# The VectorE order of a graph-aggregation and attention kernel: setup step behind the third ranking, rankings spaced wider and spread to the last tile

### What does this kernel compute?

```python
# block 1 (b: batch)
scores = where(adj != 0, -arange(N), -inf)
vals, idx = top_k(scores, 25)
feats = where(valid, X[idx], -inf)            # gather of 25 rows per row
agg = feats.max(axis=2)
agg = where(degree <= 25, maximum(agg, 0), agg)
x = x + relu(concat([X, agg]) @ W + b)        # X = layernorm(x)
# block 2
sx = layernorm(x) @ hl_w + hl_b               # 4 heads x 32
q, k, v = sx @ wq, sx @ wk, sx @ wv           # 4 query sets (experts) per head
att = softmax(q @ k.T * sqrt(32) + causal)
out = att @ v
mixed = sum_e(out_e * softmax(out @ gate_w + gate_b)_e)
f = layernorm(mixed + resid)
h = layernorm(fc2(relu(fc1(f))) + f)
x = x + h * softmax(h @ fgate_w)              # per head
```

### What does the change do?

In the model times that sort the stages, the ranking of tile g stood at 8 + 10.6 g for the first twenty tiles and then 15 tiles ahead of the gathers, every 31.3. Now the first three are 10.6 apart, the next ones up to tile 15 are 13.5 apart, and those of tiles 16 to 63 are spread evenly so that the last stands shortly ahead of its gather (36.5 apart). The steps within one ranking are 1.4 apart instead of 1.15 for tiles 3 to 14. VectorE's setup becomes a stage of its own at model time 46, which is inside the ranking of tile 3, instead of following the ranking of tile 0. The adjacency loads follow the rankings.

```diff
--- before.py
+++ after.py
@@ -92,9 +92,14 @@
     COL_US = 0.00335
     RANK = 2 * ROUNDS + 2
     AGG = 5
-    rank_time = [max(8 + 10.6 * g, gathered(g - IDX + 1) + 8) for g in range(TILES)]
+
+    AHEAD = IDX - 1
+    rank_time = [8 + 10.6 * min(g, 2) + 13.5 * max(0, min(g, AHEAD) - 2) for g in range(TILES)]
+    for g in range(AHEAD + 1, TILES):
+        rank_time[g] = rank_time[AHEAD] + (gathered(TILES - 3) - 8 - rank_time[AHEAD]) * (g - AHEAD) / (TILES - 1 - AHEAD)
+    at(46, "setup", 0)
     for g in range(TILES):
-        step = 1.15 if rank_time[g] == 8 + 10.6 * g else 3.2
+        step = 1.15 if g < 3 else 1.4 if g < AHEAD else 3.2
         at(max(0.0, rank_time[g - 2] + 1.3) if g >= 2 else 0.1 * g, "adj_load", g)
         for s in range(RANK):
             at(rank_time[g] + step * s, "rank", g, s)
@@ -967,7 +972,9 @@
                 return small.unsqueeze(len(small.shape)).broadcast_to(like)
 
             for kind, k, *more in ORDER:
-                if kind == "pre_stat":
+                if kind == "setup":
+                    setup()
+                elif kind == "pre_stat":
                     dve.wait_ge(x_in, 16 * (k + 1))
                     moments(xa, stats, mv, T, pre_dve, 3 * k)
                 elif kind == "pre_nm":
@@ -993,8 +1000,6 @@
                     elif s == RANK - 1:
                         dve.tensor_scalar(floor[:, k % IDX:k % IDX + 1], top[:, k % IDX, TOP:TOP + 1], 0.0, NEG,
                                           ALU.is_gt, ALU.mult).then_inc(floor_dve, 1)
-                        if k == 0:
-                            setup()
                     elif what == 0:
                         dve.max(eight, score[:, :]).then_inc(rank_dve, 1)
                     else:
```

### Where does the old version spend its time?

One profiled execution on the slowest core, in us unless ns is written; L12 is line 12 of the kernel. 1 busy time (PEld: TensorE's weight loads), 2 busy tenths in 40 slices (PEclk: granted clock), 3 DMA queues, 4 the chain that ended last, 5 costly groups with the idle time before them and its releaser, 6 DMA issues.

```text
span 2726.5 us, 33920 instructions
## 1 busy us (share of the span) xinstructions
PE 2003.3 (73%) x10858; PEld 1022.5 (38%) x10858; DVE 1873.8 (69%) x2739; ACT 1680.6 (62%) x3928; POOL 1616.6 (59%) x1632
## 2 busy tenths in 40 slices
PE   0013857776788787878887788887888788878985
PEld 0002423333444444334443434443444444444432
DVE  6998868775878687867777677867656465645442
ACT  0003636664777667766686666766777577867873
POOL 6675577777776776666564766655776676700000
PEclk9999757986888878988898888987899788988987
DMA  4446564666666646565644656645566456622210
GB/s 94 90 101 147 123 134 103 131 118 133 132 133 134 127 112 141 119 142 127 126 103 105 141 125 127 131 102 109 110 128 132 90 113 126 120 72 65 67 33 19
DMA packets 203208, 305.80 MB, mean 112 GB/s; under 512 B 44596, under 2 KB 103416, under 8 KB 203032
## 3 DMA queue, kind: packets, MB, share of 16 engines
q0 software_dynamic: 51200, 104.96, 26.6%
q1 hardware_dynamic: 151832, 198.68, 25.9%
HBM read 239.48 MB, written 62.95 MB: 111 GB/s over the span
## 4 chain that ended last, share of the span: by engine, by line
PE 41%; DVE 26%; ACT 14%; issue 9%; DMA 6%; SPq 3%; ACTq 0%; DVEq 0%; POOL 0%; POOLq 0%
PE PVO L861 8%; PE MX L818 7%; DVE mx L1053 7%; ACT MX L652 7%; PE G L845 6%; DVE top L999 4%; DVE score L1001 4%; PE PVO L758 4%; ACT probs L641 3%; DVE fetched L1011 3%; PE G L803 2%; DMA k_st<-sx_cols 2%; PE MX L825 2%; PE G L848 1%; DVE score L985 1%
## 5 line engine op out<-in xcount | busy, mean ns | idle before, releaser
L541 POOL DMA_INDIRECT fetched<-table,index x1600 | 1603.8, 1002 | 762.9 <-issue 477.1
L1053 DVE TENSOR_REDUCE mx<-MX 128x1 fp32r<-128x896 f32 (+6 forms) x704 | 719.3, 1025 | 517.9 <-PE MX L825 514.6
L641 ACT ACTIVATE probs<-G 128x512 f32<-128x512 f32 (+1 forms) x1216 | 682.1, 578 | 458.6 <-PE G L845 271.3
L652 ACT ACTIVATE MX<-MX,mx 128x128 f32<-128x128 f32 (+7 forms) x1024 | 735.5, 722 | 202.3 <-DVE mx L1053 198.2
L818 PE MATMUL MX<-k_st,q_st 96*128 96x512 f32 (+3 forms) x1536 | 541.5, 440 | 206.7 <-ACT MX L652 157.6
L845 PE MATMUL G<-q_st,k_st 97*128 97x512 f32 (+3 forms) x1536 | 618.0, 452 | 50.9 <-ACT probs L641 13.2
L758 PE MATMUL PVO<-still 128*128 128x256 bf16 x1438 | 430.7, 299 | 32.1 <-DMA k_st<-sx_cols 32.1
L818 PEld LDWEIGHTS MX<-k_st,q_st 96*128 96x128 f32 x1536 | 289.7, 226 | 305.8 <-ACT MX L652 217.2
L861 PE MATMUL PVO<-probs,v_sb 128*32 128x512 f32 (+3 forms) x3072 | 383.6, 575 | 14.7 <-ACT probs L641 13.7
L845 PEld LDWEIGHTS G<-q_st,k_st 97*128 97x128 f32 x1536 | 301.6, 216 | 111.2 <-ACT probs L641 26.8
L999 DVE MAX8 top<-score 128x8 f32<-128x1024 f32 x256 | 312.6, 1221 | 2.8
(11 more groups left out here) (150 smaller groups left out, 1594.9 us busy)
## 6 DMA issues: line engine op xcount, KB each, us to landing
q_st<-q_cols SPq DMA_DIRECT2D x192, 256.0 KB
adj_t<-in_adj SPq DMA_DIRECT2D x64, 512.0 KB
q_cols<-q_hl SPq DMA_DIRECT2D x64, 512.0 KB
fetched<-table,index POOLq DMA_INDIRECT x1600
rep<-sx_cols SPq DMA_DIRECT2D x256, 64.0 KB
k_st<-sx_cols SPq DMA_DIRECT2D x192, 64.0 KB
sx_cols<-sx_hl SPq DMA_DIRECT2D x16, 512.0 KB, 3.9
xa<-in_x SPq DMA_DIRECT2D x8, 512.0 KB, 7.3
```

Source lines behind the costliest of these rows:

```text
L541: pool.indirect_dma_start(fetched[k % 2][:, r, :], None, table[k // T][:, :], bass.IndirectOffsetOnAxis(ap=index[:, k % IDX, r:r + 1], axi ...
L641: act.activation(probs[k % NP][:, 0:ne * w], gbank("score", k)[:, 0:ne * w], ACT.Exp)\
L652: last = act.activation(MX[k % 2][:, base:base + n_cols], MX[k % 2][:, base:base + n_cols], ACT.Exp, bias=mx[j % 2][:, e, t:t + 1].bitcast ...
L1053: dve.tensor_reduce(mx[j % 2][:, e0:e0 + ne, t], src, AX.X, ALU.max, negate=True).then_inc(mx_dve, 1)
```

### How fast was the old version?

| | before |
|---|---|
| time, median of 3 runs | 2733.73 us (2718.95 to 2737.93) |
| the profiled execution's own time | 2728.33 us |
| its span | 2726.5 us |
| busy PE / DVE / ACT / POOL | 73% / 69% / 62% / 59% |
| the chain that ended last, by engine | PE 41%, DVE 26%, ACT 14%, issue 9%, DMA 6% |
| of it, ranking on DVE (L999, L1001, L985) | 4%, 4%, 1% |
| ranking, busy: L999 and L1001 | 312.6 and 232.0 us |
| gathers on POOL (L541), 1600 | 1603.8 us busy, idle before them 762.9 us |

### What happened to the run time?

The kernel now needs 0.71% more time.

| | before | after |
|---|---|---|
| median time | 2737.45 us (6 runs) | 2755.38 us (6 runs, 2748.27 to 2760.18) |
| ratio to before, 95% interval | | 1.0071 [1.0036, 1.0106] |
| span of the profiled execution | 2726.5 us | 2755.2 us |
| its busy PE / DVE / ACT / POOL | 73 / 69 / 62 / 59% | 73 / 68 / 61 / 59% |

The change made the kernel 0.7% slower. VectorE's work is the same (1872.3 us busy against 1873.8); only where it stands is different.

A forecast was written before the change was run, and what follows sets the result against it. Bounds: until about 320 us the first batch's gathers and aggregations, then TensorE, ScalarE and VectorE holding one another up. Start -38, moved rankings +17, lighter middle -12 give -33 us, near 2701 us, range 2665 to 2738.

The forecast's parts named there:

- The gain at the start: First batch: without the 23.4 us load wait, gathers run back to back, aggregations of tiles 3 and 7 earlier; -38 us.
- The row at 318.4 us: Profile row of the kernel before, taken as the aggregation of tile 7; after the change it was to come near 277.
- Late rankings cost nothing because VectorE is only 55% busy there: After 1840 us: some eleven rankings end up there, and VectorE, 55% busy against 76% earlier, has room; no cost in the sum.
- the case against: Strongest way to slower: late rankings delay row maxima, 46 us plus another 17 us outweigh 38 us; about 2759 us.
- the likely sum: Whole kernel: -38 + 17 - 12 = -33 us, near 2701 us; faster by over 1% was given 0.55.
- The lighter middle repays 12 us: Stretches before 1840 us: fewer rankings make them lighter, which partly repays the rankings moved out of the start-up; -12 us.
- The rankings that leave the start-up: About four rankings, 42 us of VectorE, move into the loaded part; roughly 40% of their time counts, 17 us given back.

### Why was the prediction wrong?

The change was forecast to save 33 us, at 2701 us; it cost 18 us (2755.38 against 2737.45 us, ratio 1.0071 [1.0036, 1.0106]). The main cause is the place of the rankings of tiles 16 to 63. With the change's setup and its wider 13.5 us spacing, but those rankings 15 tiles ahead of the gathers as before, the kernel took 0.9918 of the time before [0.9887, 0.9949]; with the spreading it takes 1.0071. With the spreading alone, setup and start-up left as they were, it took 1.0104 [1.0064, 1.0143]. In the text below, the lead is how much earlier than in the kernel before a tile's last aggregation step starts; the late stretch is from tile 47 to tile 63, the middle from tile 7 to tile 47.

**The gain at the start: right in mechanism and total, not in its steps.** VectorE's 23.4 us wait for the weights was to go, gathers to run back to back, and the aggregations of tiles 3 and 7 to come 35 to 40 us earlier. The wait went, the first aggregation came at 61.1 instead of 85.6 us, gathers ran back to back, and the aggregation of tile 7 started at 307.1 instead of 346.3 us: 39 us. Three details were off. Gathers need 33.3 us a tile and not 31.3 (eight tiles from 19.5 to 286.2 us with no wait), so the 34 us period of the kernel before was already close to theirs, and tile 3 was only 28.8 us earlier. The other 10 us came behind it: in the kernel before GpSimd waited 23.6 us for the aggregation of tile 4,

```profile
252.85 0.94 POOL L541 DMA_INDIRECT fetched<-table,index  x1 [23.61 <-DVE agg L1019]
```

and in the changed kernel it did not. That tile 7 still fell into the forecast range is in part luck. The row at 318.4 us, read as tile 7's, belonged to tile 6, so "near 277 us" for tile 7 was in truth the time of tile 6 (274.95). And the adjacency of tile 3 came 5.4 us late, which fell into slack. Moving the setup step alone gave 18 us of lower time (0.9932 [0.9905, 0.996]).

**Late rankings cost nothing because VectorE is only 55% busy there: wrong.** This is the step that failed, and the larger part. From the aggregation of tile 47 to that of tile 63 the changed kernel lost 43 us, and 40 us in a second trace. In that stretch it ranks 13 tiles, the kernel before 2. With the rankings of tiles 51 to 63 cut to 16 columns of 1024 the stretch lost 0 us in one trace and 5 in another, and the time fell from 1.0071 to 0.9911 of the kernel before. Busy share said nothing on this: each engine works off its own order, so a row maximum that becomes ready while a 1.22 us ranking step runs waits for it, ScalarE waits for the row maximum, TensorE for ScalarE. One such place in the changed kernel (timelines of VectorE and ScalarE; L992 is the first step of a ranking, L1058 the row maximum, which had no wait for TensorE in front of it):

```profile
2351.47 1.22 DVE L992 SCALAR_TENSOR_TENSOR score<-adj_t,prio 128x1024 f32<-128x1024 int32 x1
2352.61 1.22 DVE L1058 TENSOR_REDUCE mx<-MX 128x1 fp32r<-128x1024 f32 x1
...
2353.86 1.09 ACT L657 ACTIVATE MX<-MX,mx 128x1024 f32<-128x1024 f32 x1 [1.17 <-DVE mx L1058]
```

Between 1800 and 2400 us 33 rows of row maxima start like this, directly behind a ranking step; in the kernel before it is 7, with the late rankings emptied 5. ScalarE waited 45.3 us for row maxima there, 29.9 with the late rankings emptied and 25.4 in the kernel before; without the waits in which VectorE itself stood waiting for TensorE it is 24, 7 and 8 us. The chain that ended last shows the same in its shares of these 600 us, first the changed kernel, then the kernel before:

```profile
by line: issue 9.7%; PE PVO L866 8.1%; DVE mx L1058 7.5%; PE MX L823 7.4%; ACT MX L657 6.3%; PE G L850 5.6%; PE PVO L763 4.2%; DVE fetched L1016 3.5%; DVE top L1004 3.2%; DVE score L1006 2.8%; ACT probs L646 2.8%; PE G L808 2.7%; another co
by line: issue 10.0%; PE PVO L861 10.0%; PE MX L818 9.2%; ACT MX L652 7.4%; PE G L845 7.3%; PE PVO L758 5.0%; DVE mx L1053 4.6%; ACT probs L641 3.8%; PE G L803 2.5%; DVE fetched L1011 2.4%; DMA mixed_cols<-mixed 2.3%; DMA k_st<-sx_cols 1.9%
```

The maxima and replacements of the ranking (`top`, `score`) hold 3.2 and 2.8% of it, 36 us, and are not among the lines shown for the kernel before, the last of which has 1.9%; the row maxima hold 7.5 instead of 4.6%. That the rankings stood shortly ahead of their gathers mattered little: one gather waited 12.8 us for its indices, and 10.9 us with the late rankings emptied, where nothing was lost.

The Trainium skill says in "PSUM — Partial Sum Buffer", section "Engine vs sequencer instructions", that the queues of ScalarE, VectorE and GpSimd are strictly first in, first out; the trace agrees, as row maxima start behind ranking steps that stand in front of them, and this in a stretch in which VectorE is idle 30% of the time (422.3 of 600 us busy).

The prediction had a price for this, 46 us for eleven late rankings at 0.4 of their time, but gave it to the case against and left it out of the likely sum. Measured for eleven rankings more were 43 and 40 us, but 26 us with the spreading alone; with the rankings 11 tiles ahead of the gathers, four more of them cost 10 us where the same price gives 17. So the price is of the right size and lies at the upper end. The case against named about 2759 us, close to the 2755.38 measured, and that is in part luck: next to the late loss it counted 17 us for rankings that leave the start-up, where the first trace shows 28 us lost in the middle.

**The lighter middle repays 12 us: wrong.** Nothing was repaid. The changed kernel did fewer rankings between 400 and 1300 us than the kernel before (21 against 25), and still lost 28 us of its lead between tiles 7 and 47, in a second trace 37, and 8 and 18 in the two traces with the late rankings emptied, whose order up to tile 51 is the same. With the spreading alone it lost 10 us. What the runs set apart is how rankings fall between the aggregations. In the kernel before they are 31.3 us apart in model time, as the gathers are. With the change's start-up, but the rankings 31.3 us apart and 11 tiles ahead, the lead of 40.5 us at tile 7 was 44.3 us at tile 47, and the time 0.9887 [0.982, 0.9953]. With the same start-up and rankings 28.4 us apart, it went from 41.9 us to nothing, and the time was 1.0006 [0.9976, 1.0036]. Both did more rankings between 400 and 1300 us (25 and 27) than the changed kernel (21), and only one of them lost its lead, so the amount of ranking is not what the middle lost. Over all traces: with 31.3 us (the setup step moved alone, the new start-up alone, the lead of 11 tiles) the lead changed by -6, 2 and -4 us through the middle; the six with 28.4 or 36.5 us lost 8 to 43 us.

The timeline of VectorE shows the step in question: the end of a ranking (`floor`) and the end of an aggregation (`agg`). Kernel with a lead of eleven:

```profile
1032.34 0.14 DVE L1001 TENSOR_SCALAR floor<-top 128x1 f32<-128x1 f32 x1
...
1037.05 0.35 DVE L1024 SCALAR_TENSOR_TENSOR agg<-fetched,floor 128x128 f32<-128x128 f32 x1
...
1067.38 0.15 DVE L1001 TENSOR_SCALAR floor<-top 128x1 f32<-128x1 f32 x1
...
1071.61 0.35 DVE L1024 SCALAR_TENSOR_TENSOR agg<-fetched,floor 128x128 f32<-128x128 f32 x1
```

changed kernel:

```profile
1031.02 0.14 DVE L1001 TENSOR_SCALAR floor<-top 128x1 f32<-128x1 f32 x1
...
1049.57 0.34 DVE L1024 SCALAR_TENSOR_TENSOR agg<-fetched,floor 128x128 f32<-128x128 f32 x1
...
1076.85 0.15 DVE L1001 TENSOR_SCALAR floor<-top 128x1 f32<-128x1 f32 x1
...
1089.94 0.35 DVE L1024 SCALAR_TENSOR_TENSOR agg<-fetched,floor 128x128 f32<-128x128 f32 x1
...
1158.88 0.35 DVE L1024 SCALAR_TENSOR_TENSOR agg<-fetched,floor 128x128 f32<-128x128 f32 x1
...
1159.15 0.15 DVE L1001 TENSOR_SCALAR floor<-top 128x1 f32<-128x1 f32 x1
```

In step, a ranking ends 4.7 and 4.2 us ahead of an aggregation, and the next one starts behind it; of the 48 rankings of tiles 16 to 63, 42 end less than 8 us ahead of an aggregation. In the changed kernel it is 7 of 48: the distance drifts, 18.6 and 13.1 us, and two rankings later the ranking ends just behind the aggregation, so ranking steps fall at and between the five aggregation steps in some periods. That this meeting is what costs the time is argued, not shown: the two kernels also differ in their lead over the gathers (11 tiles against one that shrinks from about ten to two) and in the steps of one ranking (tile 15). Shown is that a spacing of 31.3 us at a fixed lead, of 11 tiles or of 15, kept the gain and one of 28.4 us did not. How much the 36.5 us spacing costs in a typical execution stays open as well; the four traces of the same order span 8 to 37 us.

**The rankings that leave the start-up** (17 us given back by four of them). No run measured this term alone. The nearest is the kernel with the rankings 31.3 us apart and 11 tiles ahead, in which four rankings more than before stand in the late stretch: its lead went from 40.5 us at tile 7 to 34.0 at tile 63, 6.5 us. Ranking on to tile 22 at 13.5 us, instead, cost the start 22 us: the lead at tile 7 was 17.4 us there and 39.2 us in the changed kernel. That fewer early rankings are worth having is suggested by this, not shown, as the intervals of the two times overlap (0.9887 [0.982, 0.9953] and 0.9918 [0.9887, 0.9949]).

The sum as measured in the first trace: -39 at the start, +28 in the middle, +43 late and -4 behind tile 63 (32.4 us there, 28.7 at the end), together +28 to +29 us in the span (2755.2 against 2726.5).

### What carries over to other kernels?

On an engine that works in a static order, background work is not free where the engine's busy share is low; it costs where it stands in front of something that another engine waits for. Take the share of such work that lies on the chain (here 0.4 of its time) and charge it wherever the work goes, the target stretch above all; that gave 46 us, and 43, 40 and 26 were measured. And when background work is interleaved with a periodic stream, try keeping its period first, though why it helped here is argued and not shown: the same start-up with a spacing of 31.3 us and a fixed lead gave 0.9887 of the time, with 28.4 us 1.0006.

### What was not expected of the hardware?

TensorE's granted clock changed with VectorE's order. From 1800 to 2400 us it was 0.84 in the changed kernel and 0.89 with nothing changed but 13 rankings on VectorE cut short, TensorE being busy 479.9 and 496.8 of the 600 us. From 900 to 1300 us it was 0.81 with rankings 28.4 us apart and 0.85 with 31.3 us and 11 tiles ahead, TensorE being busy 316.2 and 326.4 us. These are single executions; over a whole execution the clock of the kernel before ranged from 0.838 to 0.868. The Trainium skill says in "TensorE: Matmul & The Clock Gate", section "What's actually happening", that the clock is set by how busy the engine has been recently; in both pairs the trace agrees in direction, the clock being higher where TensorE was busier, but not between the kernel before (0.85 at 321.8 us busy from 900 to 1300 us) and the changed one (0.83 at 323.7 us). The lower clock has a price: for the matmuls between the aggregations of tiles 47 and 63 TensorE was busy 496 us in the changed kernel and 472 us with the late rankings emptied. So a stall made by another engine can be paid twice, as the wait and as slower matmuls behind it, though no run separates the two, and a lower granted clock in one kernel is not by itself a cause.

Executions of one kernel differed by more than the term in dispute: ten runs of the changed kernel lay between 2733.49 and 2767.4 us, and the profiled one was the slowest. One trace alone would have put the middle loss at 37 us.
